# A four-layer transformer kernel: its third phase in another order, and that phase's weights transferred at another place

### What does this kernel compute?

```python
x = x + _L2_xattn_ref(_layernorm(x, axis=-1), ctx_1024, mask_BxS2_bk0, ...)   # keys and values from ctx, 1 head
x = x + _L2_ffn_ref(_layernorm(x, axis=-1), ...)                             # one quantized matrix, bias, low-rank part
x = x + _L3_xattn_ref(_layernorm(x, axis=-1), ctx_1024, ...)
x = x + _L3_ffn_ref(_layernorm(x, axis=-1), ...)                             # 8 experts, top 2

def _L3_xattn_ref(inputs, context_sequence, ...):
    att = attention_head(inputs, inputs, inputs, Wk1, Wq1, Wv1, use_mask=True)
    norm = layer_norm(att + inputs, gamma, beta)
    att2 = attention_head(context_sequence, context_sequence, att, Wk2, Wq2, Wv2, use_mask=False)
    norm2 = layer_norm(att2 + norm, gamma, beta)
    h = jax.nn.leaky_relu(norm2 @ W1 + b1, negative_slope=LEAKY_ALPHA)
    ff = h @ W2 + b2
    norm3 = layer_norm(ff + norm2, gamma, beta)
    return jax.nn.relu(norm3)

def _L3_ffn_ref(x, gate_w, w1, w2, w3):
    scores = xt @ gate_w.T
    top_vals, top_idx = jax.lax.top_k(scores, TOP_K)
    ...
```

### What was edited?

The loop over the groups of the third phase is written out as straight code, with a bank plan of its own for the first group, the middle ones and the last. In a group's program the next group's context columns (cT) stand beside p4 and o4, its keys (kk) beside ff, and its values, row, query columns and scores (v2, tr, xT4, s2) behind ff; the router's columns, logits, ranks and lists of a group are cut into pieces that stand within the next group. The last norm's rows go to the buffer NA instead of XN, so the query's norm has XN, and that norm has statistics tiles of its own. The key mask enters the scores by a bf16 matmul of one row, and the row from tr is written by the scalar engine. The transfers of the third phase's weights and first context rows are issued when the last matmuls of the routed stage are done, ahead of the wait for the tile plan. Of the diff, its core:

```diff
@@ the queue of SyncE
-                    for dst, src in w3loads:
-                        sp.dma_start(dst, src).then_inc(sem("w3_loaded"), 16)
-                    sp.dma_start(CG[:, :, :], ...).then_inc(sem("ctx_loaded"), 16)
                 pair(start, 0, 0, False, True)
...
             ctx_loads()
+            b, n = job(jr1, ("dn",), 0)
+            sp.wait_ge(bank_full[b], n + 1)
+            for dst, src in w3loads:
+                sp.dma_start(dst, src).then_inc(sem("w3_loaded"), 16)
+            sp.dma_start(CG[:, :, :], ctx_in[0:T, :, :].rearrange("t p n -> p t n")).then_inc(sem("ctx_loaded"), 16)
             sp.wait_ge(sem("tiles_planned"), 1)
             sp.wait_ge(sem("results_zeroed"), 16 * yrows.shape[0])
             experts(1)
@@ the tensor engine, one group
+                def start(g):
+                    for u in streams:
+                        project_rows("v2", u, VO2, cT)
+                    ps, b = fill(plan, turn, ("tr",))
+                    ...
+                    for u in streams:
+                        pe.wait_ge(sem(f"query_s{u}"), g + 1)
+                        turned("xT4", u, XN)
+                    ready(plan, turn, ("tr",))
+                    for u in streams:
+                        ready(plan, turn, ("xT4", u))
+                        ready(plan, turn, ("kk", u))
+                        mine = slice((T * g + TS * u) * P, (T * g + TS * (u + 1)) * P)
+                        scores("s2", u, xT, kT, (ones[0:1, :], MROW[0:1, mine]), (ONES32, TROW[0:1, u * TS * P:(u + 1) * TS * P]))
...
                 for u in streams:
-                    turned_norm(0, "xT4", u, N1)
-                for u in streams:
-                    scores("s2", u, xT, kT, (ONES32, TROW[0:1, u * TS * P:(u + 1) * TS * P]))
-                for u in streams:
+                    turned_probs("p2", u)
                     project_rows("v4", u, W3["v4"], cT)
-                for u in streams:
-                    turned_probs("s2", "p2", u)
                     ready(plan, turn, ("p2", u))
                     weighted("o2", u, V2)
+                if prev is not None:
+                    router_cols(prev)
                 for u in streams:
-                    turned_norm(1, "xT5", u, XN)
+                    turned_norm(0, "xT5", u, XN)
+                    ready(plan, turn, ("xT5", u))
                     project_rows("f2", u, WEFF, xT)
+                if prev is not None:
+                    router_logits()
...
+                if prev is not None:
+                    list_ranks(plan, turn, prev + GROUPS)
...
                 for u in streams:
+                    ready(plan, turn, ("s4", u))
+                    turned_probs("p4", u)
+                    if following is not None:
+                        ctx_cols(following, u)
                     ready(plan, turn, ("v4", u))
                     ready(plan, turn, ("p4", u))
                     weighted("o4", u, V4)
                 for u in streams:
-                    turned_norm(3, "nT", u, N2)
+                    turned_norm(2, "nT", u, N2)
+                    ready(plan, turn, ("nT", u))
                     project("h", u, W3["h"], xT)
                 for u in streams:
+                    if following is not None:
+                        ctx_keys(u)
                     pe.wait_ge(sem(f"leaky_s{u}"), g + 1)
                     project_rows("ff", u, W3["ff"], hT3)
                 if following is not None:
-                    front(following)
-                for u in streams:
-                    turned_norm(4, "xT7", u, XN)
-                logits(plan, turn, "lg1", Wr[3])
-                list_ranks(plan, turn, g + GROUPS)
-                if following is not None:
-                    front_out()
+                    start(following)
@@ the vector engine, the end of one group
+                if following is not None:
+                    combine(following, following)
+                leaky(0)
+                if following is not None:
+                    combine_second(following)
+                leaky(1)
+                if following is not None:
+                    query_stats(following)
+                add_mlp(0)
+                if following is not None:
+                    query_rows(following)
+                add_mlp(1)
+                add_out(0)
+                add_out(1)
+                if following is not None:
+                    for u in streams:
+                        maxima(0, "s2", u)
+                dve.wait_ge(sem("norm_rows_free"), g + (PRIMED + GROUPS))
                 for u in streams:
-                    norm_apply(xrows, xn, 7 * g + 7, "normed", range(u * TS, (u + 1) * TS), f"_s{u}")
-                if following is not None:
-                    front(following)
-                    score_row(following)
-                logits_out(plan, turn)
-                lists(plan, turn, g, g + GROUPS, False)
+                    apply(u, 6, xrows, lambda t: NA[:, t, :], "out_normed")
@@ GpSimd, one group
+                powers(6 * g + 2)
                 if following is not None:
                     pool.wait_ge(sem("combined"), T * (g + 1))
                     gather(following, g + 1)
+                powers(6 * g + 3)
...
-                powers(7 * g + 6)
-                powers(7 * g + 7)
+                if prev is not None:
+                    scatter(prev + GROUPS, NA)
                 if following is not None:
-                    front(following)
-                scatter(g + GROUPS, XN)
+                    query_power(following)
+                powers(6 * g + 5)
+                if following is not None:
+                    x_bias_streams(following, "query", following + 1, BO2)
+                powers(6 * g + 6)
```

More of the change, by code:

```diff
@@ L84, in __init__, with phase @@
         self.acc = 0
-    def phase(self, keys, turns, ring=None):
+    def phase(self, keys, turns, ring=None, side=()):
         if ring is not None:
@@ L142 @@
 LAST_SHIFT = 1
-STEPS = {"phase1": 142,  "layer1": 96, "phase3": 115, "last": 16}
+END = "end"
+STEPS = {"phase1": 142,  "layer1": 96, "last": 16}
 def build(nc, ins, out):
@@ L930, in fold_weights, with phase3 @@
                     ready(folds, 0, (name,))
-            def phase3(plan, turn, g, following, front_only=False):
+            def phase3(plan, turn, g, following, prev=None, before=None):
                 def turned(name, u, rows):
@@ L955, in project_rows, with values3, scores @@
                     last.then_inc(bank_full[b], 1)
[L957 to L965, removed]
+                def values3(t):
+                    ps, b = fill(plan, turn, ("vv", t))
+                    for c in range(KC):
+                        last = mm(ps[:, :], xT[:, c, t * P:(t + 1) * P], WVV[:, c, :], c == 0, c == KC - 1)
+                    last.then_inc(bank_full[b], 1)
+                def scores(name, u, q, k, mask=None, row=None):
                     ps, b = fill(plan, turn, (name, u))
@@ L969, in scores @@
                         mm(ps[:, 0:TS * P], *mask, True, False)
+                    if row is not None:
+                        mm(ps[:, 0:TS * P], *row, False, False)
                     for t in range(TS):
@@ L975, in scores, with turned_probs @@
                     last.then_inc(bank_full[b], 1)
[L977 to L979 removed]
+                def turned_probs(pname, u):
                     ps, b = fill(plan, turn, (pname, u))
@@ L1020, in phase3 @@
+                if before is None:
+                    for u in streams:
+                        ctx_cols(g, u)
+                    for u in streams:
+                        ctx_keys(u)
+                    start(g)
                     return
                 for u in streams:
-                    turned_norm(0, "xT4", u, N1)
-                for u in streams:
-                    scores("s2", u, xT, kT, (ONES32, TROW[0:1, u * TS * P:(u + 1) * TS * P]))
-                for u in streams:
+                    b, n = job(before[0], ("s2", u), before[1])
+                    pe.wait_ge(bank_empty[b], n + 1)
+                    turned_probs("p2", u)
@@ L1034, in phase3 @@
                     project_rows("f2", u, WEFF, xT)
+                if prev is not None:
+                    router_logits()
                 for u in streams:
-                    turned_norm(2, "xT6", u, IN3)
+                    turned_norm(1, "xT6", u, IN3)
+                    ready(plan, turn, ("xT6", u))
                     project("q3", u, M3, xT)
@@ L1040, in phase3, with probs3, query4 @@
                     scores("s3", u, qT, xT, (identb[:, :], CAUSB))
[L1041 to L1044, removed]
+                def probs3(u):
+                    ready(plan, turn, ("s3", u))
+                    turned_probs("p3", u)
+                def query4(u):
                     for t in range(TS * u, TS * (u + 1)):
@@ L1288, in phase3 @@
                     copy("q3", u, cols_of(qT, u))
+                if prev is not None:
```

(112 more changed lines are left out.)

400 lines of the change are left out of this document (250 added, 150 removed).

### What did one profiled run look like?

The page is one execution under the profiler, slowest core; times in us unless marked ns, Lnnn a source line. Parts: engine busy times, 40 slices in busy tenths (PEclk is TensorE's granted clock), DMA queues, the critical chain, the costliest instruction groups (busy, mean ns, idle before and its releaser), DMA issues.

```text
span 1826.5 us, 26133 instructions
## 1 busy us (share of the span) xinstructions
PE 1344.6 (74%) x8181; PEld 1085.0 (59%) x8181; DVE 809.6 (44%) x1978; ACT 431.3 (24%) x1096; POOL 257.9 (14%) x301
## 2 busy tenths in 40 slices
PE   5776686765553289999876675767459999999970
PEld 3444444534332288888654553555359999999970
DVE  2258788688687312212347365564621211112113
ACT  2545153252121011111231222223101111111110
POOL 2010020110100200000423424232210000000015
PEclk9887786786686699999897786879579999999995
DMA  9700010100650679888200101000068878888844
GB/s 346 252 1 1 1 57 0 43 15 23 204 190 0 215 269 302 290 276 293 89 8 12 46 9 48 0 15 9 0 248 320 319 306 311 320 320 315 306 185 124
DMA packets 101129, 278.01 MB, mean 152 GB/s; under 512 B 8640, under 2 KB 74336, under 8 KB 85856
## 3 DMA queue, kind: packets, MB, share of 16 engines
q1 hardware_dynamic: 94944, 260.73, 39.5%
q0 software_dynamic: 6144, 16.79, 2.8%
HBM read 222.96 MB, written 54.53 MB: 152 GB/s over the span
## 4 chain that ended last, share of the span: by engine, by line
PE 44%; issue 22%; DVE 13%; DMA 7%; POOL 6%; SPq 4%; ACT 3%; another core or an unknown queue 1%; DVEq 0%; POOLq 0%; ACTq 0%
PE bank L656 40%; DMA work<-in_moe 5%; POOL expert_rows_in L2148 2%; DVE stats L1382 1%; DVE work L1845 1%; DVE work L1376 1%; POOL rstd L2125 1%; POOL extra L2158 1%; PE bank L938 1%; DVE row_max L1438 1%; DVE extra L1595 1%; ACT norm_cols L1242 1%; DVE extra L1598 1%; POOL work L2158 1%; PE bank L897 1%
## 5 line engine op out<-in xcount | busy, mean ns | idle before, releaser
L656 PE MATMUL bank<-norm_cols,work 128*128 128x128 f32 x3744 | 466.3, 279 | 29.1 <-DMA work<-in_moe 27.5
L656 PEld LDWEIGHTS bank<-norm_cols,work 128*128 128x128 f32 x3744 | 453.5, 195 | 47.2 <-issue 30.9
L1376 DVE TENSOR_TENSOR extra<-bank,span 128x256 f32<-128x256 f32 x234 | 99.5, 425 | 526.3 <-ACT span L1215 526.3
L656 PE MATMUL bank<-work,extra 128*128 128x256 f32 x936 | 240.1, 380 | 0.0
L1215 ACT ACTIVATE span<-bank 128x256 f32<-128x256 f32 x234 | 89.9, 384 | 556.9 <-PE bank L656 556.9
L656 PEld LDWEIGHTS bank<-work,extra 128*128 128x128 f32 x936 | 160.7, 191 | 12.4
L656 PE MATMUL bank<-weights,norm_cols 128*128 128x512 f32 (+1 forms) x192 | 91.7, 629 | 8.5 <-ACT norm_cols L1242 5.7
L656 PE MATMUL bank<-work 128*128 128x256 f32 (+4 forms) x260 | 69.8, 419 | 26.2 <-ACT work L1242 10.4
L2118 POOL TENSOR_TENSOR rstd<-var_eps,neg_half 128x4 f32<-128x4 f32 x17 | 17.3, 1017 | 501.8 <-DVE var_eps L1388 501.8
L755 PE MATMUL bank<-ident,work 128*128 128x128 f32 x256 | 53.7, 369 | 36.1 <-DVE att_rows L1376 27.3
L1158 ACT ACTIVATE work<-bank,row_max 128x128 f32<-128x128 f32 x256 | 69.8, 392 | 42.2 <-DVE row_max L1438 42.1
(11 more groups left out here) (298 smaller groups left out, 1922.6 us busy)
## 6 DMA issues: line engine op xcount, KB each, us to landing
work<-in_moe SPq DMA_DIRECT2D x78, 1024.0 KB, 8.5
work<-in_moe SPq DMA_DIRECT2D x39, 2048.0 KB, 7.6
work<-in_moe SPq DMA_DIRECT2D x39, 512.0 KB, 6.1
expert_rows_in<-zero SPq DMA_DIRECT2D x3, 5504.0 KB, 36.0
expert_rows_out<-zero SPq DMA_DIRECT2D x3, 5504.0 KB, 33.6
att_cols<-expert_rows_in SPq DMA_DIRECT2D x78, 128.0 KB, 2.2
expert_rows_out<-att_rows SPq DMA_DIRECT2D x78, 128.0 KB, 6.3
ctx_rows<-in_ctx SPq DMA_DIRECT2D x8, 512.0 KB, 3.6
```

The source lines that it names most:

```text
L656: return pe.matmul(o, l, r, start=a, stop=z)
L1376: return dve.tensor_tensor(o, a, b, op)
```

### How long did it take before?

| | |
|---|---|
| time, median of 3 runs | 1825.43 us (1821.39 to 1826.34) |
| profiled execution: its time, and its span | 1828.24 us, 1826.5 us |
| PE busy over the span | 1344.6 us (74%) |
| DVE, ACT, POOL busy | 809.6, 431.3, 257.9 us |
| chain that ended last | PE 44%, issue 22%, DVE 13%, DMA 7%, POOL 6% |
| HBM | 222.96 MB read, 54.53 MB written, 152 GB/s over the span |

### Did it help?

Run time went down by 4.3%.

The changed kernel takes 1745.49 us (median of 4 runs, 1740.97 to 1753.88) against 1825.88 us of the kernel before in the same job: 80.4 us less, a ratio of 0.957 with a 95% interval of 0.9524 to 0.9615. The profiled execution of the changed kernel took 1740.97 us, its fastest, with a span of 1739.2 us; that of the kernel before took 1828.24 us. The two traces are 87.3 us apart, 7 us more than the medians, so a difference between traces can be a few us larger than what the medians give.

What follows compares the result with a forecast made beforehand. The prediction took a serial chain of dependent steps to bound each third-phase turn. It took 65 us for three boundaries and about 10 us for the weights, together 75 us, off 1825.4: 1750 us, range 1727 to 1775.

Steps and rivals of the forecast that it cites:

- No engine is full in the third phase, so a chain bounds it: Third-phase turns of 107.15 and 103.94 us: one chain of dependent steps, 42.2 plus 60.1 us, bounds a turn, not an engine.
- 83 us with 74 us of tensor work: Third phase: turns become about 83 us, still above the 74 us that the tensor engine is busy.
- The order gives 20 to 22 us at each of three boundaries, 65 us in all: Boundaries between third-phase groups: reordering saves net 20 to 22 us each, 65 us over three.
- 37 us shrinking to 14: From a group's feed-forward sum to the next group's scores: 37 us shrink to 14, taking 23 us away.
- 14 us remain from the sum to the maxima of the next group's scores: After the sum 14 us are left: about 10 of vector work, or the tensor engine's values, row, transposes and scores overlapping it.
- the 2 us for the scatter: At a group boundary: 2 us given back because the query's norm stands behind eight scatters on GpSimd.
- Some 23 us stay from the maxima to the IN3 transpose: From the end of the last score matmuls, near 1232, to the second IN3 transpose: some 23 us stay.
- 3 us more for inserted work in the 42 us: From the second IN3 transpose to the feed-forward sum: 3 us given back for inserted list and router work.
- The head of the next group is made beside the end of this one: Third phase: the next query is normed and the context projected beside the feed-forward, part of shrinking the 37 us.
- The third phase's weights, transferred ahead of the layer-1 experts and not among their weights, give 10 us: Weights queue ahead of expert weights, where the tensor engine stands 9.92 us; transferred in the idle stretch before, about 10 us back.
- Slower, 1840 us, if the in-order queues meet badly: Inserted waits hold each engine's next step, turns grow by 5 us, weights give nothing: 1840 us; chance of slower 0.02.

### Why was the prediction right, and which of its terms were off?

The main cause of the measured outcome is that the dependent work between one group's feed-forward sum and the next group's norms was taken off the path. Before, the output, the lists, the next group's norm, transposes and scores followed each other; from one group's sum to the next were 102.3 to 108.6 us. Afterwards they are 82.2 to 85.4, and the third phase takes 375.2 us instead of 442.4. With the third phase changed and the weights transferred where they were, the kernel took 1760.5 us against 1827.3: 66.8 of the 80.4 us. Point by point:

- *No engine is full in the third phase, so a chain bounds it.* Right. The vector engine works 57 us and the tensor engine 65 in either of the first two intervals of 82 and 85 us, and these became 25 and 23 us shorter with nearly all their work left in. The forecast compared its 83 us with 74 us of tensor work as if these were fixed; they shrank to 65, at a granted clock of 0.90 to 0.92 where it had been 0.76 to 0.80.
- *The order gives 20 to 22 us at each of three boundaries, 65 us in all.* The total is right, 67.3 us, but the terms given for it do not add up to it: 37 us shrinking to 14, less 3 and 2 given back, are 18 us a boundary and 54 in all, not 20 to 22 and 65. By interval it is 25.1, 23.3 and 19.0 us. The terms were read from the last interval of before, the shortest one (102.3 us), and there 18 was close to the 19.0 measured. The other two were 107.2 and 108.6, and the forecast, which had read turns of 107.15 and 103.94, did not ask why. A part is that GpSimd issued eight scatters and then eight gathers without a break, from 1117.15 to 1138.02 us, ahead of the power (its step from a variance to a norm's factor) that the norm after the output o2 needs. With the gathers alone moved behind those norms in the kernel before, the intervals were 105.1, 103.2 and 102.4, the third phase 8.4 us shorter, and the kernel took 1815.0 us against 1827.6. The change moves them too. Why the first interval stays 2.7 us longer than the last is open.
- *14 us remain from the sum to the maxima of the next group's scores.* Mis-sized: with the 2 us for the scatter the forecast has 16, and it is 18.2 us from the third group's sum (1125.56) to the maxima (1143.78). The tensor engine's part is 13.2 us as forecast, but the vector engine's, put at about 10, is the longer one. It stands 2.85 us for the query's power, which GpSimd takes only behind eight scatters, and two of its steps run long (shown in the last section). The 2 us for the scatter were about 3: with half of the scatter left out the wait was gone and the way from the sum to the maxima fell to 15.3 and 15.4 us at the two boundaries that have one, though only one of the two intervals became shorter. The first boundary has no scatter and takes 15.4 us (958.02 to 973.37).
- *Some 23 us stay from the maxima to the IN3 transpose, which feeds the first attention head.* Right: 22.7 us before (1232.05 to 1254.75), 22.9 after (1143.78 to 1166.70).
- *3 us more for inserted work in the 42 us from the transpose to the sum.* Somewhat high: 44.1 us, so 1.9 more, and in the last group, where no head is inserted, 42.2 (1166.70 to 1208.92).
- *The head of the next group is made beside the end of this one.* This carries about half of the order's gain: with the query combined and normed only after the last sums the third phase took 410.7 us instead of 375.2, and the kernel 1778.0 us instead of 1745.5. Of the other 31.7 us (67.2 less 35.5) the gathers' place is some 8 and the loop written out some 4, if what each gave in the kernel before adds up; no run had both. The rest, near 20, I ascribe to the lists: the tensor engine stood 29.1 us for `selected` (the marks of the chosen experts, from which the lists are made) before, 26.0 of them between groups, and 3.1 after. No run tried the lists by themselves, nor the key mask's new matmul and the row written by the scalar engine, so this part is argued and not shown.
- *The clock has no term in the sum.* The forecast counts the steps of the chain and not how fast they run. Before, between the lists' input `selected` and the last scores the tensor engine was busy 8.3 to 9.1 of 11 us at a granted clock of 0.50, which is 1.2 GHz, at each of the three boundaries and on the path; afterwards it does the query's transposes and scores at 1.00. From the first transpose to the end of the scores took 9.95 us and now takes 4.95. I estimate from these rows, by half of the busy time, that the clock was worth some 4 us at each boundary, a part of the gain that the order gives; no run held the order and changed the clock.
- *The third phase's weights, transferred ahead of the layer-1 experts and not among their weights, give 10 us: the tensor engine's one wait of 9.92.* Right. With the weights alone moved the kernel took 1816.3 us against 1827.3, 11.0 us less, between 8.6 and 17 by the interval; that wait was gone, and the waits for expert weights were 17.5 us in all instead of 27.5. That it may be more than the wait has a reason in the rows: the 16 matmuls behind that wait took 3.78 us, and the same ones behind the wait of 0.73 us took 2.05.
- *Slower, 1840 us, if the in-order queues meet badly.* It did not come. One such meeting is there, the scatter ahead of the query's power, and costs about 3 us at a boundary.

The mechanism, a serial chain between groups that the new order shortens, was right. That 1750 us forecast and 1745.5 measured lie so close is in part luck. By its own terms the forecast comes to 54 and 10 us off, 1761 us. The 65 us in their place had no term behind them, and what filled the gap was not seen: the longer first two intervals, with the gathers in them. The way from the sum to the maxima, taken 2 us too short, and the inserted work, taken 1 to 3 us too long, were off in opposite directions.

### What carries over to other kernels?

Where every engine has idle time, measure one turn between two fixed points, list what stands in series between them, and ask of each piece whether its inputs are ready earlier; here the next group's head and this group's lists could both run in the waits of other work. Compare all turns and not one: an interval 5 us longer than its neighbour pointed to a run of sixteen indirect transfers ahead of one small operation that the vector engine stood 4.96 us for. Add up the terms once more at the end, and look at the clock in the very rows of the chain: here the work that followed a wait of 8 to 9 us ran at half of it. Bulk transfers for a later stage are better put in an idle stretch as soon as their destination is free; among the weights that a stage streams they cost 11 us here.

### What did the runs show of the hardware that was not expected?

**Indirect transfers hold GpSimd itself.** Each one holds it about 0.96 us, with 0.3 us to the next, so eight take some 10.5 us (1033.77 to 1044.22 in the changed kernel), and in no such run of eight does the trace show another operation of GpSimd between them.

**The tensor engine's granted clock changed with the order of the work.** Between the same sums the granted clock was 0.76 to 0.80 before, 0.90 to 0.92 after, and 0.84 with the head put back behind the end, which are mixtures of its two levels, 1.2 and 2.4 GHz. The busy time for nearly the same work was 73.5 to 75.0, 62.2 to 65.2 and 66.3 to 69.0 us. The Trainium skill, in "TensorE: Matmul & The Clock Gate", section "What's actually happening", says that throttled is the state at rest and that activity releases the clock; the three traces agree in direction. The lower clock stood where the engine had waited: after 9.01, 8.36 and 8.68 us of standing the clock was 0.50 over the next 11 us, at all three boundaries before. But the order does not fix it alone. With half of the scatter left out, and the same matmuls in the same order, the stretch from 1080 to 1086 us had 0.72 where the changed kernel had 1.00. How much of the 67 us the clock gave by itself was not measured; at the transposes and scores of the three boundaries it is some 12 us by the estimate above.

**Vector operations beside a GpSimd addition ran long.** In the changed kernel, the timeline of POOL and then that of DVE:

```profile
1049.72 2.92 POOL L2371 TENSOR_TENSOR x_stream<-x_stream,row_bias 128x512 f32<-128x512 f32 x2
```

```profile
1049.62 1.89 DVE L2030 SCALAR_TENSOR_TENSOR work<-work,rstd,row_bias 128x256 f32<-128x256 f32 x2
1051.55 1.64 DVE L2030 SCALAR_TENSOR_TENSOR x_stream<-work,x_stream 128x512 f32<-128x512 f32 x1
```

With the head put behind the end GpSimd's addition falls elsewhere, and the same two steps take, in the timeline of DVE:

```profile
1062.49 0.88 DVE L2030 SCALAR_TENSOR_TENSOR work<-work,rstd,row_bias 128x256 f32<-128x256 f32 x2
1063.40 0.69 DVE L2030 SCALAR_TENSOR_TENSOR x_stream<-work,x_stream 128x512 f32<-128x512 f32 x1
```

That is 2.0 us at each boundary, in the vector work that ends later than the scores. The Trainium skill, in "GPSIMD Engine Reference", section "Key points", says that GpSimd shares its SBUF interfaces with the vector engine and that vector instructions with two SBUF inputs contend with it. Both steps have two inputs in SBUF, and the rows agree; no run took the addition away by itself. So the work put beside the group's end was not free: it brought this and the wait of 2.85 us with it. Even so, with it put behind the end each interval was 10 to 13 us longer.
